# Where nodes without an edge point: one row behind the last edge, or 1041 of them

### What does this kernel compute?

```python
edge_index = jnp.stack([src, dst])
...                                   # layer 0: attention, then layer 1:
alpha = ex / (denom[dst] + 1e-16)
msg = xl[src] * alpha[..., None]
out = segment_sum(msg, dst, n)        # layer 1; zero where a node has no edge
out = batchnorm(out + bias)
x = x + gelu(out + h)
...                                   # layer 2: attention over src
for _ in range(2):                    # layer 3
    t = jnp.einsum('nd,rde->rne', output, weight)
    msg = t[rel_type, src] * norm[:, None]
    swh = segment_sum(msg, dst, n)
    hstate = gru_cell(swh, hstate, ...)
    output = hstate                   # the second pass reads it by src
```

### What does the change do?

The node table is filled with 50176 + 8p + r for row r (0 to 24) of partition p, so nodes without an edge carry 50176 to 51216. Both tables grow from one row behind the last edge to 1152; the two stores there write nine rows from each of 128 partitions.

```diff
+NONE_ROWS = 9
...
         for u in range(2):
-            pool.memset(s.row[u][:, :, 0:POS].bitcast(I32), c.NCH * CE).then_inc(s.no_pos, 1)
+            pool.iota(s.row[u][:, :, 0:POS].bitcast(I32), pattern=[[1, NR], [0, 1]], base=c.NCH * CE, channel_multiplier=NONE_ROWS - 1
+                      ).then_inc(s.no_pos, 1)
...
-                sp.dma_start(eo1[c.NCH * CE:c.NCH * CE + 1, :], c.zero_rows[0:1, :]).then_inc(none_saved, 16)
+                sp.dma_start(eo1[c.NCH * CE:c.NCH * CE + c.NONE, :].rearrange("(p r) f -> p r f", r=NONE_ROWS),
+                             over_rows(c.zero_rows[:], NONE_ROWS)).then_inc(none_saved, 16)
...
-                sp.dma_start(g_rows[c.NCH * CE:c.NCH * CE + 1, :], c.quiet[0][0:1, :]).then_inc(quiet_stored, 16)
+                sp.dma_start(g_rows[c.NCH * CE:c.NCH * CE + c.NONE, :].rearrange("(p r) f -> p r f", r=NONE_ROWS),
+                             over_rows(c.quiet[0][:], NONE_ROWS)).then_inc(quiet_stored, 16)
...
+    c.NONE = P * NONE_ROWS
...
-    e1, eo1, g_rows = table("e1", (edges, D)), table("eo1", (edges + 1, D)), table("g_rows", (edges + 1, D))
+    e1, eo1, g_rows = table("e1", (edges, D)), table("eo1", (edges + c.NONE, D)), table("g_rows", (edges + c.NONE, D))
```

### Where does the old version spend its time?

One profiled execution on the slowest core, in us unless ns is written; L12 is line 12 of the kernel. 1 busy time (PEld: TensorE's weight loads), 2 busy tenths in 40 slices (PEclk: granted clock), 3 DMA queues, 4 the chain that ended last, 5 costly groups with the idle time before them and its releaser, 6 DMA issues. The chain is left out here.

```text
span 6110.9 us, 85515 instructions
## 1 busy us (share of the span) xinstructions
PE 4083.9 (67%) x15111; PEld 2121.7 (35%) x15111; DVE 4738.5 (78%) x9072; ACT 3268.7 (53%) x5658; POOL 4313.4 (71%) x4877
## 2 busy tenths in 40 slices
PE   0102566655599997999977777775999677777700
PEld 0000222222244443666643333332444344444400
DVE  6887999999699997667756666665999676666689
ACT  1112555555477776888877777775776333333200
POOL 6777777777666664656547777776887577777763
PEclk9999955555699998999988888887999878888855
DMA  3442333323466666999944444442333233333388
GB/s 111 134 154 78 87 87 87 87 83 86 103 171 173 172 172 138 188 185 197 194 120 123 126 125 122 126 121 77 95 95 95 58 70 70 70 69 69 81 328 333
DMA packets 949963, 773.07 MB, mean 127 GB/s; under 512 B 661199, under 2 KB 727708, under 8 KB 945875
## 3 DMA queue, kind: packets, MB, share of 16 engines
q1 hardware_dynamic: 817197, 613.52, 34.4%
q0 software_dynamic: 125504, 131.83, 12.9%
q10 hardware_dynamic: 7174, 26.80, 1.1%
HBM read 472.43 MB, written 310.28 MB: 128 GB/s over the span
## 5 line engine op out<-in xcount | busy, mean ns | idle before, releaser
L224 ACT ACT_TABLE_LOAD x511 | 655.6, 1283 | 79.2 <-PEq L337 27.4
L1008 POOL DMA_INDIRECT l_rows<-x,l_num x392 | 444.4, 1134 | 150.0 <-issue 92.9
L1044 POOL DMA_INDIRECT m<-l2s_out,l2s_snum x392 | 396.3, 1011 | 135.8 <-issue 88.6
L1008 POOL DMA_INDIRECT l_rows<-eo,l_num x392 | 387.8, 989 | 146.8 <-issue 96.0
L1008 POOL DMA_INDIRECT l3a_rows<-m,l3a_num x392 | 411.3, 1049 | 106.2 <-issue 89.9
L1044 POOL DMA_INDIRECT xg<-l3b_out,l3b_snum x392 | 395.1, 1008 | 113.0 <-issue 89.7
L1044 POOL DMA_INDIRECT x<-l_out,l_snum x392 | 392.4, 1001 | 107.0 <-issue 91.5
L1248 POOL DMA_INDIRECT pre_src_rows<-in_x,all_idx_src x376 | 379.4, 1009 | 123.2 <-issue 123.2
L1008 POOL DMA_INDIRECT l_rows<-in_x,l_num x392 | 387.5, 988 | 106.6 <-issue 92.6
L1008 POOL DMA_INDIRECT l3b_rows<-g_rows,l3b_num x392 | 387.2, 988 | 106.2 <-issue 91.2
L1008 POOL DMA_INDIRECT l2s_rows<-vc_rows,l2s_num x392 | 383.3, 978 | 106.2 <-issue 93.4
(11 more groups left out here) (419 smaller groups left out, 13636.9 us busy)
## 6 DMA issues: line engine op xcount, KB each, us to landing
l_far<-far_d SPq DMA_DIRECT2D x196, 256.0 KB, 3.5
xg<-l2s_bg_row SPq DMA_DIRECT2D x97, 512.0 KB
dl_xin<-xg SPq DMA_DIRECT2D x31, 1600.0 KB, 10.7
l2s_bg_x<-x SPq DMA_DIRECT2D x97, 260.0 KB, 2.9
x<-ts_row SPq DMA_DIRECT2D x31, 812.5 KB
l_keep<-keep_d SPq DMA_DIRECT2D x196, 128.0 KB, 7.0
xs<-l_xT SPq DMA_DIRECT2D x98, 256.0 KB
hs<-l_hT SPq DMA_DIRECT2D x98, 256.0 KB
```

Of the source, the lines that this page charges most:

```text
L224: act.add_instruction(mybir.InstLoadActFuncSet(name=nc.get_next_instruction_name(), ins=[], outs=[], act_func_set_id=which))
L1008: pool.indirect_dma_start(self.buf[k.q][:, j, at:at + w], None, table, bass.IndirectOffsetOnAxis(ap=self.num[k.q][:, m, j:j + 1], axis=0)) ...
L1044: pool.indirect_dma_start(self.table, bass.IndirectOffsetOnAxis(ap=self.num[k.q][:, j:j + 1], axis=0), self.out[k.q][:, j, 0:self.cols], N ...
```

### What were the times without the change?

| | |
|---|---|
| median of 3 runs | 6131.08 us |
| profiled execution | 6112.65 us, span 6110.9 us |
| PE busy | 4083.9 us (67%) |
| DVE busy | 4738.5 us (78%) |
| ACT busy | 3268.7 us (53%) |
| POOL busy | 4313.4 us (71%) |
| queue q1 (loads and stores) | 613.52 MB, 34.4% of 16 engines' span |
| queue q0 (gathers and scatters) | 131.83 MB, 12.9% of 16 engines' span |

### What was predicted before the run?

The prediction took DMA as busiest in conv_edges (0.99), with TensorE limiting the gain: 6131 - 32 (TensorE idle time) + 4 (wider stores) = 6103 us, range 6055 to 6131 us in 8 of 10 cases.

### What happened to the run time?

Faster: a run takes 1.4% less time than it did.

The changed kernel takes 6040.48 us, the median of four runs (6038.23 to 6047.56), against 6129.18 us for the kernel before in the same comparison (6123.48 to 6132.24). The ratio is 0.9858, with a 95% interval of 0.9841 to 0.9875: 77 to 97 us saved. The range given reached down to 6055 us only. The two profiled executions lie 70.5 us apart, since the one of before was among its quicker ones; thirteen later runs of the kernel before had a median of 6120.49 us.

What follows compares the result with a forecast made beforehand.

Steps and rivals of the forecast that it cites:

- The main cause: conv_edges: about 0.61 of gathered rows are one row, whose many reads add 177 ns to each 277 ns gather packet.
- its 100 ns: conv_edges: a gather packet would take 100 ns in place of 277, gathers 11% of DMA time in place of 31.5%.
- No gain in the second stage that gathers by position: conv_second: packets average only 113 ns and the DMA engines are two thirds idle, so nothing was expected.
- TensorE's floor: conv_edges: equal busy time per matmul, 206 and 207 ns, means work; only about 6 us in 100 can go, 42 us.
- Three quarters of the floor: conv_edges: likeliest saving is three quarters of the 42 us that TensorE allows, 32 us.
- The whole term: conv_edges: the saving subtracted in the forecast sum, 32 us.
- The cost of the wider stores: Two stores of 1152 rows at the head of their stages: about 2 us each, 4 us if all delays first loads.
- The DMA share: conv_edges: DMA busy share falls from 0.99 to about 0.8; DMA alone would allow up to 20%, some 140 us.

### Why the direction was right and the size wrong

- **The main cause.** In `conv_edges` some 0.61 of the gathered rows had been one and the same row, and a gather packet took 277 ns where one of scattered rows took 100. With that the 16 DMA engines were busy 0.99 of the time, other loads and stores came late (a load of 128 KB landed 7.1 us after its issue, 3.7 us after the change), and TensorE stalled for them, directly or behind VectorE, in the middle of the stage never for a gather. Spread over 1041 rows a packet takes 99 ns, the stage goes from 669.9 to 600.1 us between its first and last gather, and nothing else in the trace moves on balance. With one position put back, and only the longer tables and wider stores left, the kernel took 6124.61 us, ratio 1.0007 to the kernel before; with five rows in place of 1041 it took 6044.12 us. With the one row, but 384 KB less for the other queue to load in each chunk of 512 edges, the stage took 629.7 us in place of 690.8 and the kernel 6069.72 us, though a gather packet then took 338 ns: so it is mostly the crowding of the DMA engines that stalls TensorE. The prediction named this cause, and its 100 ns was right.
- **No gain in the second stage that gathers by position.** Right. With only that stage, `conv_second`, put back to the one row the kernel took 6040.07 us.
- **The step that failed: TensorE's floor.** The prediction argued that busy time per matmul was the same, 206 and 207 ns, in a slower and a faster slice of 100 us, so that it was work and not waiting, and that only 6 us in 100 could go: 42 us over the stage. After the change TensorE is busy for all of 100 us with 509 to 511 matmuls, 196 ns each. Equal figures in two slices did not show a floor, since both held stalls, and a stall also slows the matmuls behind it. The granted clocks of the two slices, 0.98 and 0.96, stood in the rows that the prediction read and were not used. At 196 ns, 454 matmuls are 89 us of work in 100, not 93, and 475 are 93, not 98. The whole of 2500 to 3000 us, before and then after (the first two figures behind the length are TensorE's matmul and weight-load busy time with their counts, the third figure from the end is its granted clock):

```profile
2500.00:3000.00 500.00, 470.92 (x2272) 313.58 (x2271) 350.83 (x569) 408.19 (x568) 293.95 (x355) 0.97 0.99 192
```

```profile
2500.00:3000.00 500.00, 500.00 (x2538) 343.99 (x2536) 389.20 (x633) 455.60 (x636) 326.70 (x398) 1.00 0.86 215
```

At the 197 ns of the second line the 2272 matmuls of the first are 448 us of work. So 29 us of idle time and 23 us of what counted as busy could go; over the 669.9 us of the stage that makes 39 and 31 us, an estimate from these two lines, and 70 us were measured. The idle time the prediction had, as 42 us; the 31 us it put at nothing.

How a stall does this is to be seen in one stretch of the trace before (windows of 7 us, same columns):

```profile
2702.00:2709.00 7.00, 5.10 (x20) 3.31 (x20) 5.33 (x9) 4.19 (x7) 1.92 (x4) 0.76 0.80 220
2709.00:2716.00 7.00, 7.00 (x37) 4.81 (x36) 4.28 (x7) 5.38 (x8) 3.54 (x6) 1.00 0.93 171
```

and in TensorE's timeline of the same stretch (start, us, line, output and input, count, idle time before and its releaser):

```profile
2702.84 0.63 PE L1867 MATMUL l_p_back<-all_ident,l_x 128*128 128x128 f32 x4 [1.76 <-DVE l_x_rows L1823]
2704.53 0.60 PE L1111 MATMUL l_p_ea<-all_ident,l_ea 128*32 128x128 f32 x4 [1.06 <-DMA l_ea<-in_edge_attr]
2705.00 0.94 PE L1878 MATMUL l_p_oT<-all_ident,l_rows 128*128 128x128 f32 x4
2705.72 1.92 PE L800 MATMUL l_n_p_cen<-l_x,all_w_center 128*128 128x512 f32 x2
...
2712.97 0.60 PE L1878 MATMUL l_p_oT<-all_ident,l_rows 128*128 128x128 f32 x4
2713.41 1.02 PE L800 MATMUL l_n_p_cen<-l_x,all_w_center 128*128 128x512 f32 x2
```

Behind two idle stretches of 1.76 and 1.06 us the granted clock of the window is 0.76, a mean of the levels 1.2 and 2.4 GHz, and the same pair of matmuls takes 1.92 us that takes 1.02 us a turn later at 1.00. In windows of 1 us the clock is 1.00 up to 2705 us, 0.50 from 2706 to 2708 us, and 1.00 again from 2709 us. All of the 1.92 us counts as busy. By its mean of 0.97 over the 500 us above, 3% of them, the clock accounts for some 15 of the 23 us, an estimate; what makes up the rest is not shown. The Trainium skill, "TensorE: Matmul & The Clock Gate", section "Part 1: The HAM clock gate", puts it that the throttled state is the default and that activity releases it; the trace agrees, with the clock at 1.00 in the middle of the stage once the stalls are gone. The Trainium skill, "Trainium Kernel Development and Optimization", section "Performance Expectations", calls matmul busy time a bad measure of how close a kernel is to its roofline; here it was bad also as a measure of the floor of a stage.

- **Three quarters of the floor.** The prediction took 32 us out of its 42, as if some stalls would stay. In the middle of the stage none stayed: TensorE is busy 100.00 of 100 us. So this factor was too low as well, by 10 us. The whole term, put at 32 us, measured 69.8 us in the two traces. With the one position put back it was more, as the stage then took 690.8 us, 90.7 more than after the change; the medians, 6129.18 and 6040.48 us, lie 88.7 us apart.
- **The cost of the wider stores.** 4 us were put down for two stores of 1152 rows, each at the head of the stage that writes its table. About none was found: from the store at the head of `conv_gatv2` to the last store of `eo1` it is 798.8 us before and 799.3 us after, and from the one at the head of `conv_first` to the last store of `g_rows` 577.5 and 577.0 us.
- **The DMA share.** 0.8 was forecast and 0.85 came, since the stage now runs its other loads and stores in less time (q1 rose from 67.2% to 73.4%). The DMA engines no longer bound the stage; TensorE does, busy for 100.00 of 100 us.

### What carries over to other kernels?

When many entries of an index list share one default row, look at the time per packet of the gather queue in that stage against a stage with scattered rows; a few copies of the row are enough, five were here. Here it paid in the stage whose DMA engines were near full, at a share of 0.99; the one at 0.34 gained nothing. And before busy time per matmul is taken for a floor, set it against the granted clock, and take the floor from a turn of the loop that runs at 1.00 without a stall.

### What did the runs show of the hardware that was not expected?

- Gathering one 256-byte row again and again is dear, and five neighbouring rows are as cheap as 1041. In `conv_edges` a packet of four rows took 275 to 277 ns with one row, 99 ns with five, 101 with 25, 99 with 1041.
- The price of the one row is not fixed. It was 275 ns a packet in `conv_edges`, 338 ns there when other loads moved 384 KB a chunk less, and in `conv_second` the mean of gathers and scatters rose only from 84 to 110 ns. What it depends on, the pace of the gathers or what else the engines do, stays open.
- The kernels with one row seem to vary more: 24 runs of the kernel before lay between 6108 and 6135 us, and 16 runs of the four kernels with five rows or more in `conv_edges` between 6035 and 6049 us. In the first comparison, of four runs each, both spread over 9 us. The stage itself took 669.9 and 690.8 us in the two traces that have one row and all loads, and 600.1 to 601.6 us in the four with more.
